# An edge network on one core: GELU on two units in one ScalarE instruction

### What does this kernel compute?

```python
def _mlp(x, W1, b1, g, beta, W2, b2):
    h = x @ W1 + b1
    h = (h - mean(h)) * rsqrt(var(h) + 1e-5) * g + beta
    return gelu(h) @ W2 + b2

edge_out = _mlp(concat(x_i, x_j), We1, be1, ge, bge, We2, be2)   # (b, 64, 64, 128)
messages = einsum('bij,bijd->bid', adjacency * (1 - eye), edge_out)
out = x + _mlp(concat(x, messages), Wn1, bn1, gn, bgn, Wn2, bn2)
```

### What was edited?

One ScalarE instruction does the GELU of units u and u+1, for even u. It waits until `z` of unit u+1 is written, covers 2048 columns, and counts two units done. The rest of ScalarE's order stays: what stood after GELU 0, 2, ... now stands after GELU 0+1, 2+3, ...

```diff
             def edge_gelu(k, u):
-                act.wait_ge(z_done, k.unit_count(u))
-
-                nc.scalar.activation(g[:, u % GELU_RING], z[:, u % GELU_RING], ACT.Gelu).then_inc(g_done, 1)
+                act.wait_ge(z_done, k.unit_count(u + 1))
+                s = u % GELU_RING
+                nc.scalar.activation(g[:, s:s + 2].rearrange("q s t f -> q (s t f)"),
+                                     z[:, s:s + 2].rearrange("q s t f -> q (s t f)"), ACT.Gelu).then_inc(g_done, 2)
...
             def iteration(k):
                 for u in range(UNITS):
-                    if k.exists():
+                    if k.exists() and u % 2 == 0:
                         edge_gelu(k, u)
                     if u == 0 and (k + 1).exists():
                         copy_rwT(k + 1)
```

### Where does the old version spend its time?

How to read it: one execution, slowest core, us unless ns; L and a number is a source line. 1 busy time by engine, 2 the same in 40 slices (tenths; PEclk the granted TensorE clock), 3 DMA queues, 4 the chain that set the end, 5 groups by cost and what they waited for, 6 DMA issues and landing times.

```text
span 840.1 us, 32847 instructions
## 1 busy us (share of the span) xinstructions
PE 764.0 (91%) x10885; PEld 527.0 (63%) x10885; DVE 712.8 (85%) x1133; ACT 658.6 (78%) x1156; POOL 568.9 (68%) x1566
## 2 busy tenths in 40 slices
PE   2599999989999899998999999998999989999996
PEld 1367666656666566665666666665666656666654
DVE  8499998779998798886988878987888979988995
ACT  2299988769888788886877868878788869888884
POOL 5777776757777677765766757667577766767741
PEclk9999999989999999998999989999899999999998
DMA  2667766665676666675666656766566766666650
GB/s 58 172 159 182 173 174 155 155 174 143 164 178 157 152 177 165 153 173 136 159 172 152 162 138 167 173 156 159 145 163 160 186 154 157 173 166 167 170 136 11
DMA packets 217860, 130.72 MB, mean 156 GB/s; under 512 B 87281, under 2 KB 195185, under 8 KB 217713
## 3 DMA queue, kind: packets, MB, share of 16 engines
q1 hardware_dynamic: 217712, 128.70, 61.3%
HBM read 69.93 MB, written 58.72 MB: 153 GB/s over the span
## 4 chain that ended last, share of the span: by engine, by line
SPq 36%; DMA 23%; PE 22%; issue 12%; DVE 4%; POOL 1%; ACT 1%; DVEq 0%; POOLq 0%; ACTq 0%
DMA store_w<-rwT 18%; PE up L881 9%; SPq L295 8%; PE msg L899 7%; SPq L327 7%; SPq L328 6%; DMA lsta<-store_s 4%; SPq L339 3%; SPq L297 3%; SPq L334 3%; DVE z L728 2%; SPq L320 2%; PE p L841 1%; SPq L306 1%; PE p L862 1%
## 5 line engine op out<-in xcount | busy, mean ns | idle before, releaser
L728 DVE TENSOR_TENSOR z<-up,rwa 128x1024 f32<-128x1024 f32 x512 | 611.9, 1216 | 96.9 <-PE up L881 63.3
L605 ACT ACTIVATE g<-z 128x1024 f32<-128x1024 f32 x512 | 533.9, 1064 | 92.5 <-DVE z L728 87.2
L881 PE MATMUL up<-gmov,lsta 114*128 114x512 f32 x1024 | 363.3, 448 | 42.6 <-issue 21.0
L899 PE MATMUL msg<-g,wsel 128*32 128x128 f32 x8192 | 281.7, 279 | 0.0
L899 PEld LDWEIGHTS msg<-g,wsel 128*32 128x32 f32 x8192 | 211.6, 111 | 92.6 <-issue 61.7
L881 PEld LDWEIGHTS up<-gmov,lsta 114*128 114x128 f32 x1024 | 174.0, 207 | 88.8 <-issue 43.2
L449 POOL TENSOR_TENSOR nt<-y 128x64 f32<-128x64 f32 x192 | 57.3, 298 | 94.7 <-DVE y L688 84.6
L450 POOL TENSOR_TENSOR nt<-nt,ve 128x64 f32<-128x64 f32 x192 | 62.7, 327 | 15.0
L451 POOL TENSOR_TENSOR nt<-newton_c,nt 128x64 f32<-128x64 f32 x192 | 61.7, 322 | 15.0
L501 POOL TENSOR_TENSOR vpe<-mv,eps 128x1 f32<-128x1 f32 x64 | 12.1, 190 | 77.1 <-DVE mv L709 77.1
L549 ACT COPY xT<-p 128x128 f32<-128x128 f32 x64 | 17.1, 267 | 47.7 <-PE p L834 47.7
(11 more groups left out here) (110 smaller groups left out, 843.1 us busy)
## 6 DMA issues: line engine op xcount, KB each, us to landing
store_b<-ab_hl SPq DMA_DIRECT2D x128, 256.0 KB
gmov<-store_b SPq DMA_DIRECT2D x128, 256.0 KB, 4.0
gmov<-store_a SPq DMA_DIRECT2D x64, 256.0 KB, 4.5
store_a<-ab_hl SPq DMA_DIRECT2D x128, 64.0 KB
store_s<-s_hl SPq DMA_DIRECT2D x64, 128.0 KB, 2.9
lsta<-store_s SPq DMA_DIRECT2D x128, 64.0 KB
xin<-in_x SPq DMA_DIRECT2D x64, 64.0 KB, 2.9
store_w<-rwT SPq DMA_DIRECT2D x64, 64.0 KB, 4.1
```

The lines of the kernel that those rows point to most:

```text
L605: nc.scalar.activation(g[:, u % GELU_RING], z[:, u % GELU_RING], ACT.Gelu).then_inc(g_done, 1)
L728: nc.vector.tensor_tensor(z[:, u % GELU_RING], up[u % 2][:], r.unsqueeze(2).to_broadcast([128, TILES, D]), ALU.mult).then_inc(z_done, 1)
L881: last = nc.tensor.matmul(up[u % 2][:, 4 * par:4 * par + 4, :].rearrange("q t f -> q (t f)"), selector[:, h], gmov[k.ring(2)][0:K_ROWS, 2 ...
L899: last = nc.tensor.matmul(msg[k.ring(2)][32 * c:32 * c + 32, 0:D], ws[:, at0:at0 + 32], g[:, u % GELU_RING, tile, :], start=(u == 0 and tl ...
```

### How long did it take before?

| | before |
|---|---|
| time, median of 3 | 844.41 us (840.23 to 847.49) |
| profiled execution, span | 840.1 us (the fastest of the three timed runs: 840.23 us) |
| TensorE busy | 764.0 us (91%) |
| VectorE busy | 712.8 us (85%) |
| ScalarE busy | 658.6 us (78%), 1156 instructions |
| GpSimd busy | 568.9 us (68%) |
| VectorE `scale`, L728 | 512 x 1216 ns = 611.9 us, idle before it 96.9 us |
| ScalarE edge GELU, L605 | 512 x 1064 ns = 533.9 us, idle before it 92.5 us |
| chain that ended last | sync queue 36%, DMA 23%, TensorE 22%, issue 12%, VectorE 4%, ScalarE 1% |

### What was predicted before the run?

Two nearly equal cycles bound the kernel: the sync queue (12.3 us a pair) and VectorE with TensorE and ScalarE (VectorE busy 11.1). Added 8 us, 9 us and 5 us sum to 22 us: 866 us, 846 to 888.

### What happened to the run time?

New time over old: 1.1195, so slower.

The changed kernel takes 943.69 us (943.04 to 946.11), before 844.1 us (each the median of four runs): the ratio is 1.1195, 95% interval 1.1129 to 1.1261. Predicted were 866 us, 846 to 888. It is slower, as forecast, but by 99.6 us and not by 22.

A forecast was written before the change was run, and what follows sets the result against it.

The forecast's parts named there:

- The step that failed: ScalarE: GELU 2 and 3 start when z of unit 3 ends, 414.28 us, and run to 416.2.
- Columns and width: ScalarE's GELUs: 2048 columns take 1.90 us against 2 x 1.06, saving at most 0.2 us per two units.
- Latency against work: ScalarE, 78% busy: little work is removed, latency is added as the first unit waits for the second; slower by over 1% 0.76.
- The low parts and mT: Behind GELU 2+3: subtraction 1.1 us later stalls VectorE, 12.2 us a pair; TensorE waits for mT, about 12.4.
- The queue that was to hide it: Sync queue, 12.3 us a pair: needs the low parts only at 419.34 us, so hides the delay where it leads.
- the turns of the loop: TensorE's 3.30 us stop once a loop turn: some 1.3 us more of it stays, seven times, 9 us.
- The first seven pairs: Pairs where TensorE and VectorE lead: they pay about 8 us.
- The 5 us for jitter: Between two cycles of equal length, the queue's and that of VectorE with TensorE and ScalarE: about 5 us.

### Why was the prediction right about the direction and wrong about the size?

**The main cause.** When units 0 and 1 share a GELU, ScalarE starts it only behind z of unit 1. The copy of rwT (the transposed factors and weights of the next pair) stands behind it in ScalarE's order, so it leaves the PSUM bank `p1` late. TensorE's transpose of x for a later pair must wait for that copy, because it writes the same columns of the bank; and the transpose stands in TensorE's order ahead of the product of unit 3. TensorE waited there 80.0 us in total (not at all before), z of unit 3 came about 1.3 us late, and nearly every pair took 13.6 us. Three kernels without this link, each by another edit, agree: with the copy of rwT put ahead of the GELU 867.2 us, with x transposed into another bank 867.4 us, with units 0 and 1 kept apart 867.8 us, against 943.7 us with it and 844 to 847 us before. So taking the link away gives back some 76 us of the 99.6. The other 21 to 22 us are of the size that the prediction had counted, but the trace shows another route to them (below). With the copy left late and only the bank changed, the queue still waited 34 us for rwT and the time was the same, so the late store is not the cause.

**The step that failed.** The prediction took z of unit 3 to end where it ended before, and looked at the copies only behind GELU 2 and 3. In fact z of unit 3, which started 1.24 us behind z of unit 2 before, started 2.52 us behind it in the changed kernel. The copies behind GELU 0+1 were not followed to their readers. They would have led to the transpose: in the trace of before the copy of rwT ended 0.17 us ahead of it, and the change moves the copy by over 2 us (the second unit's z and 0.9 us of GELU more). Both use the same columns, so the data alone require this wait. By the Trainium skill, PSUM — Partial Sum Buffer, section "PSUM bank collisions raise a hardware error", accesses of two engines are to be guarded by bank, not by address. By that rule other columns of the same bank would not lift the wait. No run here tries other columns or shows a collision; what the runs show is that the wait, 80.0 us in total, and 76 us of the time are gone once x has another bank.

**Columns and width.** Estimated were 1.90 us for the two units; the instruction took 1.919 us on the mean, against 2 x 1.064. ScalarE's busy time fell by 28 us. That this is worth something where ScalarE is waited for is shown too: with two narrow instructions behind the same wait the kernel took 952.8 us, 9 us more. The step from 1024 to 2048 columns is 0.855 us, 0.835 ns a column. By the Trainium skill, ScalarE: Activation LUTs, section "Step-by-step: what each stage is for", it is 0.833 ns an element; the trace agrees.

**Latency against work.** That the first unit's wait for the second would cost more than the width saves was right, and it is nearly all of the loss. With two narrow instructions, setting both waits apart again and moving nothing else took the time from 952.8 to 857.2 us. The Trainium skill says it in Perfetto Trace Analysis, section "Optimizing Scalar/DVE Operations": larger operations can help "if the engine is saturated", and where it is not but causes bubbles on others, breaking instructions up may finish work sooner. The runs agree with the second half: ScalarE was 78% busy and had waited 92.5 us for z in front of its GELUs, and the wide instruction took 943.7 us where two narrow ones with their own waits took 857.2. No run here has a saturated ScalarE.

**The low parts and mT.** The prediction let VectorE stall 1.1 us at the low parts (its subtraction into `ab_hl` for a later pair), and TensorE wait for mT (the transposed messages). In the changed kernel VectorE stalled 23.2 us in 58 times, 0.4 us each; with rwT copied first 35.2 us in 60 times, 0.6 us each; TensorE's longest wait for mT was 0.6 us, once, in either, as before the change. In their place TensorE waited for g2T (the node network's GELU, which stands behind GELU 2+3) ahead of the transpose of the messages (20.5 us; with rwT copied first 33.1 us), which delays the products of units 6 and 7, and in the trace the chain runs there. The prediction had worked out 12.2 to 12.4 us a pair, and the kernels without the rwT link show 12.3 us. That the number fits is in part luck, as it came from two other waits. No run takes the wait for g2T or the stall at the low parts away alone, so how the 21 to 22 us divide between them stays open.

**The queue that was to hide it.** The prediction let the sync queue hide the delay wherever it leads. With a cycle of 13.6 us it leads nowhere: it fell from 36% of the chain to 1% and waited 86.5 us for the low parts (13.8 before).

**The sum.** 22 us were forecast for the delay behind the later GELUs, and the three kernels without the rwT link are 21 to 22 us slower than the kernel before. Of the terms, the turns of the loop fit best: with rwT copied first the six long pairs at the turns took 16.4 to 16.6 us against 14.6 to 15.5 before, 8 us together, where 9 were forecast. The first seven pairs cost 4 us and not 8, and the pairs behind the last turn, which had no term, 7 us. The 5 us for jitter had no row behind them; the pairs between the turns did take 5 us more, but no run shows jitter as the reason. What was left out was the 1.3 us more that the link puts on each pair.

**The shares do not add.** With units 0 and 1 alone in one instruction the kernel took 937.2 us, 92 us more than before; with the other three shared and these two apart, 867.8 us, 21 us more; with all four, 99.6 us more. Once the transpose is late, TensorE's own 8.3 us of work fill the rest of the pair, so that the other three add only 0.4 us to a usual pair (13.2 to 13.6 us). And the two totals are as near as 6 us only because the kernel with one shared instruction lost some 21 us in fifteen pairs of 14.5 to 14.7 us, in each of which the mean granted clock of TensorE was 0.88 and not 1.00.

### What carries over to other kernels?

When an instruction is made to wait for more, list everything that stands behind it in its engine's order, and follow each item to its readers and to whoever wants its buffer back, through all engines; the shortest slack among them decides (here 0.17 us, at a copy of 0.25 us). An engine that waits for its input gains little from wider instructions: here the width was worth 9 us of the whole time, and the wait that came with it cost 95.6. If they are wanted, move the copies that others wait for ahead of them: one such move gave back 76 us, though it did not bring the kernel below its time before.

### What did the runs show of the hardware?

With only units 0 and 1 shared, fifteen pairs took 14.5 to 14.7 us where the others took 13.2, and in each of the fifteen the mean granted clock was 0.88, in the others 1.00 outside the pairs at and right behind the turns of the loop. So a lower clock goes with every one of these long pairs, 21 us together. In the one looked into more closely, TensorE was busy for 0.10 us in a stretch of 1.80 us, and in the 3.00 us behind it the granted clock was 0.50, the lower of its two levels (1.2 of 2.4 GHz), while TensorE was busy throughout; before and after it was 0.98. A similar gap one pair earlier, 1.74 us of waiting at the same transpose, was followed by the full clock, so the gap alone does not decide it, and what does stays open. At half clock the 32 matmuls of a weighted sum took 1.93 us and not 1.08. The mean clock of that run was 0.95, of the changed kernel 0.979.
